# A selective-scan block with a mixture of experts inside it: dt and the gate's silu in PSUM, the routing row requested earlier, the first chunk's repeats in halves

### Which function is being tuned?

```python
# x: (4, 256, 24, 24), layer-normed over channels, pixel-shuffled to (4, 2304 steps, 64)
u, z = split(seq @ in_proj.T); u = silu(causal_conv4(u))          # 128 inner channels
dt, Bm, Cm = split(u @ x_proj.T)
dt = softplus(dt @ dt_proj.T + dt_b)
def step(h, (dt_t, B_t, C_t, u_t)):                              # h: 128 channels x 16 states
    h = exp(dt_t[:, :, None] * A) * h + (dt_t * u_t)[:, :, None] * B_t[:, None, :]
    return h, einsum('bdn,bn->bd', h, C_t)
x = x + unshuffle(((y + u * D) * silu(z)) @ out_proj.T)
# then 8 experts (hidden 256, inner 256) on 512 tokens, each token weighted by its routing row:
#   gate = min(g, 7); up = clip(u, -7, 7); x += w_e * down_e((up + 1) * gate * sigmoid(1.702 * gate))
```

### Which lines change?

It has four parts. Softplus writes dt over its own PSUM input, VectorE multiplies du from there, and a new ScalarE copy (`copy_dt`) brings dt into SBUF for the write to DRAM, so du is now written ahead of dt. The gate's silu goes to the PSUM bank `WZ_` in place of the SBUF tile, and its product with the routing row comes one scan earlier. The routing row `WR` of the next expert is requested ahead of the chunk's spread in place of behind it. For chunk 0 alone, du and dt come back in two halves by rows of the tile, and C in a first quarter and the rest. `du_product` of the next chunk comes one scan earlier. Waits follow the new places.

```diff
-        SGL = PA[:, 0:NTOK]
+        TSQ2 = PA[:, 0:NTOK]
+        SGL = WZ_[:, 0, :]
...
-                sp.wait_ge(s_dt, k + 1)
-                sp.dma_start(scr_dt[k], DTS[:]).then_inc(s_odt, 16)
                 sp.wait_ge(s_du, k + 1)
                 sp.dma_start(scr_du[k], DU[:]).then_inc(s_odu, 16)
+                sp.wait_ge(s_dts, k + 1)
+                sp.dma_start(scr_dt[k], DTS[:]).then_inc(s_odt, 16)
...
+            def spread_first():
+                sp.wait_ge(s_du, 1)
+                sp.dma_start(scr_du[0], DU[:]).then_inc(s_odu, 16)
+                sp.wait_ge(s_dts, 1)
+                sp.dma_start(scr_dt[0], DTS[:]).then_inc(s_odt, 16)
+                sp.wait_ge(s_odu, 16)
+                sp.wait_ge(s_odt, 16)
+                for h in range(2):
+                    for dst, src, done in ((DUREP, scr_du, s_fdu), (DTREP, scr_dt, s_fdt)):
+                        for n in range(4):
+                            sp.dma_start(dst[0][32 * n:32 * n + 32, 2 * h:2 * h + 2, :],
+                                         src[0][64 * h:64 * h + 64].rearrange("(r d) t -> d r t", r=2)).then_inc(done[h], 16)
+                    if h == 0:
+                        sp.wait_ge(s_c, 1)
+                        sp.dma_start(scr_c[0].rearrange("n q t -> q n t"), CROW[:]).then_inc(s_oc, 16)
+                sp.wait_ge(s_oc, 16)
+                for q0, q1, done in ((0, 1, s_fc), (1, NQ, s_rc[0])):
+                    for n in range(4):
+                        sp.dma_start(CREP[0][32 * n:32 * n + 32, q0:q1, :], scr_c[0, n, q0:q1].rearrange("q t -> (q t)")
+                                     .partition_broadcast(32)).then_inc(done, 16)
...
+                if k >= K0 + 2 and (k - K0) % 2 == 0:
+                    sp.wait_ge(s_lsw, k - K0)
+                    sp.dma_start(WR[:], scr_w[(k - K0) // 2].partition_broadcast(P)).then_inc(s_wl, 16)
...
-                    if e + 1 < NLOOP:
-                        sp.wait_ge(s_lsw, 2 * e + 2)
-                        sp.dma_start(WR[:], scr_w[e + 1].partition_broadcast(P)).then_inc(s_wl, 16)
...
+                    pe.wait_ge(s_lsw, 2 * e + 3)
...
+                if k >= K0:
+                    pe.wait_ge(s_lsw, k - K0 + 1)
...
                 act.wait_ge(s_wd, k + 1)
+                nc.scalar.activation(WD_[:, 0, :], WD_[:, 0, :], ACT.Softplus, bias=DTB).then_inc(s_dt, 1)
+
+            def copy_dt(k):
+                act.wait_ge(s_du, k + 1)
                 passed(act, s_odt, 16 * k)
-                passed(act, s_du, k)
-                nc.scalar.activation(DTS[:], WD_[:, 0, :], ACT.Softplus, bias=DTB).then_inc(s_dt, 1)
+                nc.scalar.activation(DTS[:], WD_[:, 0, :], ACT.Copy).then_inc(s_dts, 1)
...
-                act.wait_ge(s_rdt[k % 2], 64 * (k // 2 + 1))
+                if k == 0:
+                    act.wait_ge(s_fdt[r // 2], 64)
+                else:
+                    act.wait_ge(s_rdt[k % 2], 64 * ((k + 1) // 2))
...
-                if n:
-                    act.wait_ge(s_lsw, n)
+                act.wait_ge(s_z, K0 + n + 1)
                 nc.scalar.activation(SGL, GR, ACT.Silu, scale=-ALPHA, bias=CA7[:]).then_inc(s_lsg, 1)
...
+            copy_dt(0)
...
+                        if s == 0 and r == 1 and k < NCH - 1:
+                            copy_dt(k + 1)
...
-                nc.vector.tensor_tensor(DU[:], U[k % 2][:], DTS[:], ALU.mult).then_inc(s_du, 1)
+                nc.vector.tensor_tensor(DU[:], U[k % 2][:], WD_[:, 0, :], ALU.mult).then_inc(s_du, 1)
...
-                dve.wait_ge(s_rdu[k % 2], 64 * (k // 2 + 1))
+                if k == 0:
+                    dve.wait_ge(s_fdu[0], 64)
+                else:
+                    dve.wait_ge(s_rdu[k % 2], 64 * ((k + 1) // 2))
...
-                        if s == 0 and r == 3 and not last:
+                        if s == 0 and r == 2 and not last:
                             du_product(k + 1)
...
-                        if k >= K0 and s == 3 and r == 2:
+                        if k >= K0 and s == 3 and r == 1:
                             weight_gate(k - K0)
...
-                if q == 0:
+                if m == 0:
+                    pool.wait_ge(s_fc, 64)
+                if q == 0 and k or m == 1:
...
-                pool.wait_ge(s_rdu[k % 2], 64 * (k // 2 + 1))
+                if k == 0:
+                    pool.wait_ge(s_fdu[1], 64)
+                else:
+                    pool.wait_ge(s_rdu[k % 2], 64 * ((k + 1) // 2))
```

More of the change, by code:

```diff
@@ L206, in build @@
         s_dt = sem("dt_ready")
+        s_dts = sem("dt_copied")
         s_du = sem("du_ready")
@@ L215, in build @@
         s_rc = [sem(f"c_repeated{p}") for p in range(2)]
+        s_fdt = [sem(f"first_dt_repeated{h}") for h in range(2)]
+        s_fdu = [sem(f"first_du_repeated{h}") for h in range(2)]
+        s_fc = sem("first_c_repeated")
         s_out = sem("stored")
@@ L309, in store @@
                 return n
-            spread(0)
+            spread_first()
             sp.wait_ge(s_rt, 6)
@@ L402, in loop_gate @@
                     pe.wait_ge(s_txn, 1)
-                    pe.wait_ge(s_dt, K0 + 2)
+                    pe.wait_ge(s_du, K0 + 2)
+                    pe.wait_ge(s_dts, K0 + 2)
                 else:
@@ L416, in loop_up @@
                     pe.wait_ge(s_lin, n)
-                pe.wait_ge(s_dt, min(K0 + n + 3, NCH))
+                pe.wait_ge(s_du, min(K0 + n + 3, NCH))
+                pe.wait_ge(s_dts, min(K0 + n + 3, NCH))
                 for i in range(2):
@@ L476, in dt_step @@
                 pe.wait_ge(s_u, k + 1)
-                passed(pe, s_dt, k)
+                passed(pe, s_du, k)
+                passed(pe, s_dts, k)
                 nc.tensor.matmul(WD_[:, 0, :], WDT[:], U[k % 2][:], start=True, stop=True).then_inc(s_wd, 1)
@@ L534, in variance_part @@
                 pe.wait_ge(s_sq, 2 * b + h + 1)
-                pe.wait_ge(s_dt, k + 2)
+                pe.wait_ge(s_du, k + 2)
+                pe.wait_ge(s_dts, k + 2)
                 for i in range(R):
@@ L595, in _ @@
                             pe.wait_ge(s_tsq, i + 1)
-                            mm = nc.tensor.matmul(WU_[:, 0, :], AVG[:], (GR, SGL)[i], start=(i == 0), stop=(i == 1))
+                            mm = nc.tensor.matmul(WU_[:, 0, :], AVG[:], (GR, TSQ2)[i], start=(i == 0), stop=(i == 1))
                         mm.then_inc(s_tvar, 1)
@@ L807, in _ @@
                             act.wait_ge(s_txc, 1)
-                            nc.scalar.activation((GR, SGL)[r - 1], XT[:, r - 1, :], ACT.Square).then_inc(s_tsq, 1)
+                            nc.scalar.activation((GR, TSQ2)[r - 1], XT[:, r - 1, :], ACT.Square).then_inc(s_tsq, 1)
                         if k == K0 and s == 1 and r == 0:
```

### Where does the old version spend its time?

The page is one execution under the profiler, slowest core; times in us unless marked ns, Lnnn a source line. Parts: engine busy times, 40 slices in busy tenths (PEclk is TensorE's granted clock), DMA queues, the critical chain, the costliest instruction groups (busy, mean ns, idle before and its releaser), DMA issues.

```text
span 616.7 us, 6153 instructions
## 1 busy us (share of the span) xinstructions
PE 453.2 (73%) x1612; PEld 183.2 (30%) x1612; DVE 533.7 (87%) x545; ACT 420.9 (68%) x678; POOL 498.5 (81%) x148
## 2 busy tenths in 40 slices
PE   5837787876866775959696868686978696868596
PEld 3413232332413231313132323232333232213142
DVE  3349999999999999999789979997999899979643
ACT  3646877869684787777757777777678777765610
POOL 0039999999999698989778989898889898989800
PEclk9867698879789699798979797979787979769699
DMA  5299392936557346565655484747564746471001
GB/s 208 72 248 215 87 204 66 193 102 142 134 108 167 79 120 130 124 125 137 164 136 131 112 189 115 153 111 189 122 145 112 189 122 144 120 182 60 26 26 44
DMA packets 36490, 81.02 MB, mean 131 GB/s; under 512 B 5024, under 2 KB 6960, under 8 KB 34152
## 3 DMA queue, kind: packets, MB, share of 16 engines
q1 hardware_dynamic: 36312, 80.28, 54.6%
q10 hardware_dynamic: 144, 0.36, 0.2%
HBM read 68.22 MB, written 12.40 MB: 131 GB/s over the span
## 4 chain that ended last, share of the span: by engine, by line
DVE 21%; issue 12%; DMA 12%; PE 11%; ACT 11%; POOL 7%; SPq 5%; DVEq 0%; ACTq 0%; POOLq 0%
DVE HS L964 13%; DMA WR<-scr_w 10%; POOL PR L1138 6%; DVE DB L946 4%; ACT DA L714 3%; PE WPZ L435 2%; PE YP L519 2%; DVE DU L937 2%; ACT L838 2%; DMA scr_du<-DU 2%; ACT L832 2%; SPq L292 1%; SPq L287 1%; SPq L297 1%; PE BQ L492 1%
## 5 line engine op out<-in xcount | busy, mean ns | idle before, releaser
L1138 POOL TENSOR_TENSOR PR<-HS,CREP 128x2048 f32<-128x2048 f32 x72 | 333.1, 4627 | 46.9 <-DVE HS L964 46.9
L964 DVE TENSOR_TENSOR_SCAN HS<-DA,CARRY,DB 128x512 f32<-128x512 f32 (+1 forms) x256 | 298.0, 1199 | 13.8 <-ACT DA L714 13.8
L714 ACT ACTIVATE DA<-DTREP,AN 128x512 f32<-128x512 f32 x288 | 195.2, 685 | 138.4 <-DVE HS L964 130.6
L1148 POOL TENSOR_TENSOR DB<-DUREP,BS 128x1024 f32<-128x1024 f32 x72 | 170.2, 2364 | 39.3 <-DMA DUREP<-scr_du 34.2
L492 PE MATMUL BQ<-U,WB 128*128 128x512 f32 x144 | 97.8, 767 | 88.0 <-DVE DB L946 82.3
L519 PE MATMUL YP<-PR,PB 128*32 128x512 f32 x576 | 92.9, 696 | 28.0 <-POOL PR L1138 28.0
L946 DVE TENSOR_TENSOR DB<-DUREP,BQ 128x1024 f32<-128x1024 f32 x72 | 86.0, 1194 | 6.9 <-DMA DUREP<-scr_du 6.5
L964 DVE TENSOR_TENSOR_SCAN HS<-DA,HINIT,DB 128x512 f32<-128x512 f32 (+1 forms) x64 | 62.6, 997 | 6.5 <-ACT DA L714 6.5
L492 PEld LDWEIGHTS BQ<-U,WB 128*128 128x128 f32 x144 | 27.2, 222 | 128.7 <-DVE DB L946 119.1
L705 ACT ACTIVATE BS<-BQ 128x512 f32<-128x512 f32 x72 | 41.7, 579 | 1.9 <-PE BQ L492 1.9
L454 PE MATMUL WPU<-XN,WU 128*128 128x256 f32 (+1 forms) x190 | 40.5, 361 | 3.4 <-DVE XN L877 2.7
(11 more groups left out here) (144 smaller groups left out, 484.5 us busy)
## 6 DMA issues: line engine op xcount, KB each, us to landing
DUREP<-scr_du SPq DMA_DIRECT2D x72, 256.0 KB, 4.6
DTREP<-scr_dt SPq DMA_DIRECT2D x72, 256.0 KB, 7.6
CREP<-scr_c SPq DMA_DIRECT2D x72, 256.0 KB, 10.5
scr_dt<-DTS SPq DMA_DIRECT2D x18, 256.0 KB, 2.0
scr_du<-DU SPq DMA_DIRECT2D x18, 256.0 KB, 2.0
GU<-in_gate_up SPq DMA_DIRECT2D x8, 512.0 KB, 12.0
X<-in_x SPq DMA_DIRECT2D x4, 576.0 KB, 6.7
DN<-in_down SPq DMA_DIRECT2D x8, 256.0 KB, 11.4
```

Of the source, the lines that this page charges most:

```text
L714: nc.scalar.activation(DA[:, n % RING_A, :], DTREP[k % 2][:, r, :], ACT.Exp, scale=AN[:, 4 * q + r:4 * q + r + 1]).then_inc(s_da, 1)
L964: ins = nc.vector.tensor_tensor_scan(H[m % 2][:, r, cols], DA[:, n % RING_A, cols], DB[m % 2][:, r, cols], start[:, at:at + 1], ALU.mult, ...
L1138: nc.gpsimd.tensor_tensor(PR[m % 2][:], H[m % 2][:], CREP[k % 2][:, q, :].unsqueeze(1).to_broadcast([P, NR, T]), ALU.mult).then_inc(s_prod, 1)
L1148: nc.gpsimd.tensor_tensor(DB[m % 2][:, 2:4, :], DUREP[k % 2][:, 2:4, :], BS[m % 2][:].unsqueeze(1).to_broadcast([P, 2, T]), ALU.mult).then ...
```

### What were the times without the change?

| | |
|---|---|
| median of 3 runs | 622.21 us (619.49 to 622.41) |
| the profiled execution | 618.52 us, span 616.7 us |
| VectorE busy | 533.7 us (87%) |
| GpSimd busy | 498.5 us (81%) |
| TensorE busy | 453.2 us (73%) |
| ScalarE busy | 420.9 us (68%) |
| GpSimd's product, x72, mean | 4,627 ns |
| GpSimd's half of the drive, x72, mean | 2,364 ns |
| ScalarE idle ahead of the decays, waiting for scans | 130.6 us |

### Faster or slower?

Run time went down by 6.5%.

The kernel after takes 578.96 us (median of 5 runs, 577.49 to 581.63), the kernel before in the same comparison 619.49 us: a ratio of 0.9348, with a 95% interval of 0.9302 to 0.9393. That is 40.5 us less. (The 622.21 us of the page before are the median of 3 of these 5 runs.)

What follows compares the result with a forecast made beforehand. Taking VectorE and GpSimd to bound the kernel together, the prediction summed 5 us at the start, about 3 in chunks 1 to 5 and 24 of 30 from chunk 6 on: 622 - 32 = 590 us, range 578 to 603.

Steps and rivals of the forecast that it cites:

- The price of the products: VectorE's du and silu product: each falls to about 680 ns, the excess being time lost against GpSimd; 15.5 and 8.4 us.
- The routing row: VectorE's wait for the routing row, 11.2 us, goes, since the request moves ahead by most of a chunk.
- four fifths: From chunk 6 on: 24 us taken of the 30 counted, as waits for decays and GpSimd's time per chunk come near.
- GpSimd's 28 us per chunk: Chunks with the experts: GpSimd's work of 4 x (4.63 + 2.36) us, against VectorE's 30 us.
- The start: Chunk 0: du written about 3 us sooner and half a transfer waited for, so the first product starts some 5 us sooner.
- The half transfer: Chunk 0: only half a transfer is waited for, part of the some 5 us by which the first product should start sooner.
- The early chunks: Chunks 1 to 5: about 3 of 4.3 us gained, as GpSimd holds there.
- The added copy: ScalarE's copy behind VectorE's du: about 0.6 us per chunk, which should hide as ScalarE idles 130 us for scans.
- The way to a slower kernel: ScalarE's copy empties the ring of three every chunk, costing some 2.5 us x 17, for about 628 us; chance of slower 0.03.

### Why was the prediction right, and what in it was not?

The prediction was 590 us, 32 us less than the 622 of the first runs before, with 578 to 603 as the range. Measured were 579.0 us against 619.5, 40.5 us less. The direction and the range hold, the range only just (1 us above its lower end); the gain was put a fifth too low.

**The main cause.** About half of the gain is that two products on VectorE, du and the expert's silu product, no longer read two SBUF tiles, so they and GpSimd no longer wait for each other. Before, such a product took 0.67 to 0.69 us when GpSimd was idle or all but done as it started; otherwise it took up to 2.65 us and ended 0.54 to 0.56 us behind the end of GpSimd's running instruction, and GpSimd's next one was held up by 0.45 us. With these operands alone changed the kernel took 598.8 us, 20.9 less. With the early routing row, the halves of chunk 0 and du's place as well it took 588.2 us, another 10.7 less, and with the silu product's new place as well 579.0, the last 9.2. With the operands alone undone the new kernel took 599.6, 20.6 more.

TensorE's mean granted clock was higher too, 0.905 to 0.908 against 0.862 to 0.884, but the time does not follow it: two executions of the kernel before at 0.864 and 0.884 took 619.71 and 620.02 us.

**The price of the products: right.** The claim was that 1,540 and 1,375 ns were about 680 ns of work plus time lost to GpSimd, worth 15.5 and 8.4 us. They came to 663 and 672 ns, 15.8 and 8.4 us. The other side was missed: GpSimd's product that followed du had taken 4.98 us in place of 4.53, and its mean fell from 4,627 to 4,530 ns, 7.0 us over 72.

**The routing row: right in the wait, not settled by it.** The 11.2 us of waits went. Yet with the early request alone the old kernel gained only some 5 us, since 7.3 us came back as a slower silu product, which then met GpSimd's instruction; and the new kernel with the late request idled 16.5 us for the row and took 12.3 us more. The wait's size in the old trace was neither its worth alone nor its worth beside the rest.

**The step that fell short: the silu product's new place was put at nothing.** From chunk 6 on 30 us were counted, for the row, the silu product and du, and four fifths of them, 24 us, taken. From the first product of chunk 6 to the last product the time fell from 358.4 to 326.5 us, 31.9 us. The parts that were counted brought 24.9 of it (16.7 with the operands, 8.2 more with the early row), so the four fifths held for them. The other 7.0 us came with the product's place, which no term of the sum had. It moved one scan ahead, into the gap in which VectorE waits for the decays behind ScalarE's table loads; put back behind the gap, the same 0.67 us product cost the whole kernel 9.2 us over 12 chunks, and the waits for decays rose from 16.1 to 23.9 us. GpSimd's 28 us per chunk, given as a reason for the discount, were counted with the old, held-up product; undisturbed chunks now run in 27.2 us.

**The start: too high, 5 us for 2.1.** du was to be written 3 us sooner, and half a transfer was to be waited for. The write was requested at 24.28 us against 25.35, 1.1 us sooner, as the projection of u took 3.84 us in place of 2.43. In that profile the granted clock was 0.58 and 0.57 in the stretches from 16 to 18 and from 18 to 20 us, so mostly at the 1.2 GHz level, against 1.00 (2.4 GHz) in both before the change, where it fell later, to 0.55 and 0.60 from 22 to 26 us. In the six microseconds ahead of the projection TensorE had been busy for 3.35 us in both traces. The change does not explain the fall: the kernel with the early routing row alone, whose start is that of the old kernel, had it too (0.52 and 0.63, the projection 3.84 us).

The half transfer failed as a step: GpSimd's first product needs all four scans of its slot, and the last two read the second half. The first decays started 4.1 us sooner, but the third stood for the second half of dt until 38.06 us. Behind it came ScalarE's copy of B, VectorE's next drive, and the second scan at 40.44 us, only 2.7 us sooner than before (43.14). Of these 0.6 us went to du, which now stands ahead of the fourth scan; with du one scan later the time from the second scan to the first product was 3.77 us in place of 4.36. ScalarE's copy of C for chunk 1 also stood 2.96 us ahead of the first decays, until C of chunk 0 was written; as the third decay still waited 1.37 us for its half, this did not set the first product.

**The early chunks: right.** GpSimd and VectorE both stood at 9, and about 3 us were expected of chunks 1 to 5. From the first product to the first of chunk 6, 3.6 us went; chunks went from 28.2 to 27.2 or 27.5 us.

**The added copy: right.** ScalarE's copy of dt waited 2.5 us for VectorE in four cases, and the waits of scans for decays did not rise (20.3 us before, 16.1 after). The way to a slower kernel did not come about. Its time of 628 us does not follow from its own price either: 2.5 us x 17 on top of 590 are 632.

### What carries over to other kernels?

Where GpSimd works back to back, look for VectorE operations with two SBUF inputs whose mean is well over that of the same size with one input in PSUM. Each can cost twice, on VectorE and on GpSimd's next instruction, and one operand left in the PSUM bank where it was made frees both. Then put what is short and reads at most one SBUF tile into the gaps that another engine's table loads leave, and give such a move a term of its own in the sum. The size of a wait in the old trace is a poor price for its removal while the instruction behind it can wait for GpSimd instead.

### What did the runs show of the hardware that was not expected?

What a VectorE product with two SBUF inputs loses to GpSimd depends on what GpSimd runs. The same silu product took 1,375 ns on average in the old place, 1,980 without the wait for the routing row ahead of it, and 2,703 one scan earlier, where it met the product of 4.5 us. And a small copy is not safe: in the trace before, of VectorE and of GpSimd, a copy of 8 elements per partition stood until GpSimd's product ended (199.86 against 199.84 us), and a second one until GpSimd's drive ended (202.17 against 202.14), while a copy of 504, taken in a strided order, ran in 0.68 us beside the same product. Why the two kinds of copy differ was not tested.

```profile
195.77 0.68 DVE L1000 COPY XT<-X 128x504 f32<-128x504 f32 x1 [0.52 <-ACT X L746]
196.36 3.50 DVE L1002 COPY XT<-X 128x8 f32<-128x8 f32 x1
...
200.37 1.80 DVE L1002 COPY XT<-X 128x8 f32<-128x8 f32 x1
```

```profile
195.33 4.51 POOL L1138 TENSOR_TENSOR PR<-HS,CREP 128x2048 f32<-128x2048 f32 x1 [0.46 <-DVE HS L964]
199.80 2.34 POOL L1148 TENSOR_TENSOR DB<-DUREP,BS 128x1024 f32<-128x1024 f32 x1
```
